# Graph layer with a routed feed-forward stage: logits from raw rows, slots in three rounds, longer fillers

**Trace summary.** The page is one execution under the profiler, slowest core; times in us unless marked ns, Lnnn a source line. Parts: engine busy times, 40 slices in busy tenths (PEclk is TensorE's granted clock), DMA queues, the critical chain, the costliest instruction groups (busy, mean ns, idle before and its releaser), DMA issues.

```text
span 948.7 us, 25299 instructions
## 1 busy us (share of the span) xinstructions
PE 856.0 (90%) x9781; PEld 609.8 (64%) x9781; DVE 607.2 (64%) x1681; ACT 258.7 (27%) x631; POOL 505.8 (53%) x510
## 2 busy tenths in 40 slices
PE   6799999999999879989999887987789999999994
PEld 6577676777667567656665665877335667776663
DVE  8678788887878888877887874232202445544434
ACT  3633233323322353123343311223002211112220
POOL 4277777777777777777777770000453233323211
PEclk9899999999999999999999987555799999999998
DMA  9436563333333333333333334013132333344200
GB/s 302 134 110 173 153 169 111 111 111 105 108 108 110 107 110 105 110 107 111 108 108 109 107 107 141 29 56 117 62 121 89 107 124 122 104 143 143 75 13 9
DMA packets 51155, 105.45 MB, mean 111 GB/s; under 512 B 12721, under 2 KB 32716, under 8 KB 48994
## 3 DMA queue, kind: packets, MB, share of 16 engines
q0 software_dynamic: 24240, 63.37, 23.1%
q1 hardware_dynamic: 24642, 39.20, 12.6%
q10 hardware_dynamic: 2160, 1.35, 0.5%
HBM read 88.48 MB, written 17.90 MB: 112 GB/s over the span
## 4 chain that ended last, share of the span: by engine, by line
PE 38%; POOL 37%; issue 13%; DVE 5%; DMA 4%; ACT 1%; DVEq 0%; POOLq 0%; SPq 0%; ACTq 0%
POOL w_sb L392 35%; PE ps L1366 12%; PE ps L1355 11%; DMA w_sb<-y_dram,idx_sb 3%; PE ps L1301 2%; POOL buf_dram L413 2%; PE ps L1084 2%; PE ps L1319 2%; PE ps L1310 2%; PE ps L1104 2%; PE ps L1137 1%; DVE region L746 1%; PE ps L1346 1%; PE ps L1131 1%; PE ps L1096 1%
## 5 line engine op out<-in xcount | busy, mean ns | idle before, releaser
L392 POOL DMA_INDIRECT w_sb<-y_dram,idx_sb x416 | 404.8, 973 | 154.4 <-issue 122.5
L746 DVE TENSOR_TENSOR region<-ps,w_sb 128x384 f32<-128x384 f32 x416 | 210.1, 546 | 0.0
L1163 PE MATMUL ps<-work,region 128*64 128x24 f32 x2496 | 203.0, 217 | 0.0
L1165 PE MATMUL ps<-work,region 128*64 128x24 f32 x2496 | 200.1, 212 | 0.0
L1165 PEld LDWEIGHTS ps<-work,region 128*64 128x64 f32 x2496 | 182.1, 139 | 0.0
L1163 PEld LDWEIGHTS ps<-work,region 128*64 128x64 f32 x2496 | 181.0, 139 | 0.0
L1160 PE MATMUL ps<-work,region 128*64 128x24 f32 x832 | 118.1, 221 | 42.3 <-DVE region L746 41.0
L1160 PEld LDWEIGHTS ps<-work,region 128*64 128x64 f32 x832 | 82.0, 138 | 86.2 <-DVE region L746 66.9
L1161 PE MATMUL ps<-work,region 128*64 128x72 f32 x832 | 136.8, 247 | 0.0
L742 DVE TENSOR_TENSOR region<-ps,w_sb 128x256 f32<-128x256 f32 x208 | 87.2, 419 | 75.3 <-DMA w_sb<-y_dram,idx_sb 69.4
L1137 PE MATMUL ps<-fc_sb,h_sb 64*128 64x256 f32 x832 | 123.2, 416 | 0.6 <-ACT h_sb L503 0.6
(11 more groups left out here) (186 smaller groups left out, 1136.9 us busy)
## 6 DMA issues: line engine op xcount, KB each, us to landing
w_sb<-in_w SPq DMA_DIRECT2D x8, 1024.0 KB
zT<-in_w SPq DMA_DIRECT2D x8, 1024.0 KB
w_sb<-y_dram,idx_sb POOLq DMA_INDIRECT x416
resid<-in_x SPq DMA_DIRECT2D x5, 640.0 KB, 10.0
y_dram<-region SPq DMA_DIRECT2D x25, 128.0 KB, 1.7
out<-resid SPq DMA_DIRECT2D x5, 640.0 KB, 3.3
buf_dram<-zeros SPq DMA_DIRECT2D x8, 387.0 KB
zT<-buf_dram SPq DMA_DIRECT2D x8, 387.0 KB, 5.2
```

What stands on the lines that cost most here:

```text
L392: pool.indirect_dma_start(xg[:, k, j, :], None, y_dram[:], bass.IndirectOffsetOnAxis(ap=idx_sb[:, g, j:j + 1], axis=0)).then_inc(rows_in[k ...
L746: last = V.tensor_tensor(prod[:, b, j, 128:512].rearrange("p (c a u) -> p c a u", c=3, a=2), bc(w[:, j, 128:256].rearrange("p (a u) -> p a ...
L1163: T.matmul(bank[0:64, c - 1], prod[:, b, j, c * P:c * P + 64], m[:, 0], start=False, stop=(j == GT - 1 and c == 3), skip_group_check=True)
L1165: last = T.matmul(bank[64:128, 3], prod[:, b, j, c * P + 64:(c + 1) * P], m[:, c], start=False, stop=(j == GT - 1 and c == 3), skip_group_ ...
```

**Timings so far.**

| what | value |
|---|---|
| time, median of 3 runs | 951.13 us (951.01 to 952.05) |
| time of the profiled execution | 950.69 us |
| span of the profiled execution | 948.7 us |
| mean granted TensorE clock, share of full speed | 0.927 |
| TensorE matmul busy | 856.0 us (90%) |
| VectorE busy | 607.2 us (64%) |
| ScalarE busy | 258.7 us (27%) |
| GpSimd busy | 505.8 us (53%) |

**Computes.**

```python
xn = layernorm(x)
x = x + gnn(xn, ...) + mix(xn[None], ...)[0]     # edge messages summed per node; linear attention
x = x + ffn(layernorm(x)[None], ...)[0]

# ffn, h of T = 3125 rows
logits = h @ gate_w + gate_b                     # E = 8 experts
probs = softmax(logits); idx = argmax(probs); prb = probs[idx]
one_hot = one_hot(idx, E)
pos = (cumsum(one_hot, axis=0) * one_hot).sum(-1) - 1
kept = pos < C                                   # C = 489 slots for each expert
buf[idx, pos] = h                                # rows over the capacity dropped
y = relu(buf @ w1 + b1) @ w2 + b2
out = x + y[idx, pos] * (prb * kept)
```

**Patch.**

- The gate's logits are formed from the raw row in `resid` instead of the normalized one: the gate's weights have their mean over the rows taken out once (two small matmuls into `gsum_ps` and two VectorE operations), and the product is multiplied by the row's inverse deviation afterwards. Transposes wait for `x2_ready` and run two tiles behind `lin2`, instead of five.
- The slots are found in three rounds of 10, 10 and 5 tiles. Ranks are summed in one PSUM bank: a base, matmuls of `ones` with the one-hot tiles for the tiles behind, and a triangular matmul. The scatters of a round start when its slots are there.
- The filler of 128 columns at each `lin2` is gone; `lin2` has three PSUM banks instead of four. Fillers of 512 columns are put into the last eight pairs of the edge stage, between its last two sums, and around the ranks; 18 instead of 36 stand before the experts.

The core of the diff (removed VectorE code is in the listing above):

```diff
+ROUNDS = ((0, 10), (10, 20), (20, 25))
...
+        def gate_bank(r):
+            return ps[:, (3, 6, 3)[r]]
...
-            pool.wait_ge(S["slots_ready"], 1)
             for t in range(NT):
+                for r, (t0, t1) in enumerate(ROUNDS):
+                    if t == t0:
+                        pool.wait_ge(S["slots_ready"], r + 1)
+                        pool.wait_ge(S["xl_ready"], t1)
                 pool.indirect_dma_start(buf_dram[:], bass.IndirectOffsetOnAxis(ap=scat_i[:, t:t + 1], axis=0),
                                         xl[:, t, :], None).then_inc(S["scattered"], 16)
...
-            def xl_transposed(t):
+            def x2_transposed(t):
                 act.wait_ge(S["xlT_ps"], t + 1)
                 if t >= 2:
                     act.wait_ge(S["gate_ps"], t - 1)
                 A.copy(xlT[:, t % 2], ps[:, 4 + t % 2, 0:256].rearrange("p (k c) -> p k c", k=2)).then_inc(S["xlT_sb"], 1)
+            def exponents(r):
+                t0, t1 = ROUNDS[r]
+                act.wait_ge(S["l_sub"], r + 1)
+                A.activation(rt[:, 1, t0 * E:t1 * E], rt[:, 0, t0 * E:t1 * E], ACT.Exp).then_inc(S["l_exp"], 1)
+
+            for t in range(TB):
+                x2_transposed(t)
             for g in range(NODE_TURNS):
                 tiles = slice(g * TB, (g + 1) * TB)
                 act.wait_ge(S["x2_var"], g + 1)
                 A.activation(ln_std[:, tiles], ln_var[:, tiles], ACT.Sqrt).then_inc(S["x2_std"], 1)
-                act.wait_ge(S["xl_scale"], g + 1)
                 for t in range(g * TB, (g + 1) * TB):
+                    if t + TB < NT:
+                        x2_transposed(t + TB)
+                    if t == g * TB:
+                        act.wait_ge(S["xl_scale"], g + 1)
                     normalized(t)
-                    if t % TB > 0:
-                        xl_transposed(t - 1)
-                xl_transposed(g * TB + TB - 1)
-
-            act.wait_ge(S["l_sub"], 1)
-            A.activation(rt[:, 1, :], rt[:, 0, :], ACT.Exp).then_inc(S["l_exp"], 1)
+                for r in range(len(ROUNDS) - 1):
+                    if (g + 1) * TB == ROUNDS[r][1]:
+                        exponents(r)
+            exponents(len(ROUNDS) - 1)
...
+            dve.wait_ge(S["gsum_ps"], 1)
+            for k in range(2):
+                V.scalar_tensor_tensor(gatew[:, k, :], ps[:, 5, 0:E], -1.0 / D, gatew[:, k, :], ALU.mult, ALU.add)
+            V.tensor_scalar(iota_m[:, 0:E], iota8, -float(E), None, ALU.add)
+            V.tensor_scalar(iota_m[:, E:2 * E], iota8, float(SLOTS), -1.0, ALU.mult, ALU.add).then_inc(S["slot_base"], 1)
...
+            def part(n, r):
+                t0, t1 = ROUNDS[r]
+                return rt[:, n, t0 * E:t1 * E].rearrange("p (t e) -> p t e", e=E)
+            def column(n, r):
+                return rcol[:, n, ROUNDS[r][0]:ROUNDS[r][1]]
+            def experts_chosen(r):
+                t0, t1 = ROUNDS[r]
+                n = t1 - t0
+                lg = logits[:, t0 * E:t1 * E].rearrange("p (t e) -> p t e", e=E)
+                dve.wait_ge(S["gate_ps"], t1)
+                V.tensor_tensor(lg, gate_bank(r)[:, 0:n * E].rearrange("p (t e) -> p t e", e=E), bc(ln_scale[:, t0:t1], 2, E),
+                                ALU.mult).then_inc(S["logits_read"], 1)
+                dve.wait_ge(S["logits_read"], r + 1)
+                link(V.tensor_tensor(lg, lg, bc(gateb_b[:], 1, n), ALU.add))
+                link(V.tensor_reduce(column(0, r), lg, AX.X, ALU.max))
+                V.tensor_tensor(part(0, r), lg, bc(column(0, r), 2, E), ALU.subtract).then_inc(S["l_sub"], 1)
+                dve.wait_ge(S["l_sub"], r + 1)
+                link(V.tensor_scalar(part(2, r), part(0, r), 0.0, None, ALU.is_ge))
+                link(V.tensor_tensor(part(3, r), part(2, r), bc(iota_m[:, 0:E], 1, n), ALU.mult))
+                link(V.tensor_reduce(column(3, r), part(3, r), AX.X, ALU.min))
+                hot_now = V.tensor_tensor(part(4, r), part(3, r), bc(column(3, r), 2, E), ALU.is_equal)
+                if t1 == NT:
+                    link(hot_now)
+                    hot_now = V.tensor_scalar(rt[:, 4, (NT - 1) * E:], rt[:, 4, (NT - 1) * E:], valid, None, ALU.mult)
+                hot_now.then_inc(S["hot_ready"], 1)
+            def slots_found(r):
+                t0, t1 = ROUNDS[r]
+                dve.wait_ge(S["hot_ready"], r + 1)
+                if t1 < NT:
+                    V.tensor_reduce(hsum[:, r, :], part(4, r).rearrange("p t e -> p e t"), AX.X, ALU.add).then_inc(S["hsum_ready"], 1)
+                dve.wait_ge(S["l_exp"], r + 1)
+                link(V.tensor_reduce(column(1, r), part(1, r), AX.X, ALU.add))
+                V.reciprocal(column(2, r), column(1, r))
+                dve.wait_ge(S["pre_ps"], r + 1)
+                V.tensor_tensor(part(9, r), ps[:, 7, t0 * E:t1 * E].rearrange("p (t e) -> p t e", e=E), part(4, r),
+                                ALU.mult).then_inc(S["pre_read"], 1)
+                dve.wait_ge(S["pre_read"], r + 1)
+                link(V.tensor_reduce(column(4, r), part(9, r), AX.X, ALU.add))
+                V.scalar_tensor_tensor(column(5, r), column(3, r), float(SLOTS), column(4, r), ALU.mult, ALU.subtract)
+                link(V.tensor_tensor(column(6, r), column(4, r), trash_row[:, t0:t1], ALU.subtract))
+                if t1 == NT:
+                    link(V.tensor_scalar(rcol[:, 6, NT - 1:NT], rcol[:, 6, NT - 1:NT], valid, None, ALU.mult))
+                link(V.scalar_tensor_tensor(column(7, r), column(5, r), -9.0 * SLOTS, column(6, r), ALU.is_gt, ALU.mult))
+                V.scalar_tensor_tensor(xl[:, t0:t1, D], column(5, r), -9.0 * SLOTS, column(2, r), ALU.is_gt, ALU.mult)
+                V.tensor_tensor(scat_i[:, t0:t1], column(7, r), trash_row[:, t0:t1], ALU.add).then_inc(S["slots_ready"], 1)
+            dve.wait_ge(S["om_added"], NT)
+            V.tensor_scalar(xl[:, :, D + 1:D + 2], trash_row.unsqueeze(2), -float(TRASH + SKIP), None, ALU.add)
+            for g in range(NODE_TURNS):
+                for t in range(g * TB, (g + 1) * TB):
+                    gnn_added(t)
+                    if g > 0 and t % TB == 0:
+                        x2_scales(g - 1)
+                r = g // 2 - 1
+                if g % 2 == 0 and r >= 0:
+                    experts_chosen(r)
+                x2_variance(g)
+                if g % 2 == 0 and r >= 0:
+                    slots_found(r)
+            experts_chosen(len(ROUNDS) - 1)
+            slots_found(len(ROUNDS) - 1)
...
+            pe.wait_ge(S["later_in"], 16 * 14)
+            for k in range(2):
+                last = T.matmul(ps[:, 5, 0:E], ones, gatew[:, k, :], start=(k == 0), stop=(k == 1))
+            last.then_inc(S["gsum_ps"], 1)
...
                 if h == 0 and i + 1 < EDGE_TURNS:
                     hidden(i + 1)
                 node_slot(p)
+                if p == OM_SLOT + NT:
+                    pe.wait_ge(S["om_squares"], NT)
+                if p >= OM_SLOT + NT:
+                    keep_busy(1, 7)
                 sums(2 * p)
+                if p == PAIRS - 1:
+                    keep_busy(2, 7)
                 sums(2 * p + 1)
-            keep_busy(4, 7)
+            keep_busy(2, 7)
...
+            pe.wait_ge(S["slot_base"], 1)
+            T.matmul(ps[:, 7, 0:NT * E].rearrange("p (t e) -> p t e", e=E), ones[0:1, :], bc(iota_m[0:1, E:2 * E], 1, NT),
+                     start=True, stop=False, skip_group_check=True)
-                if t >= 4:
-                    pe.wait_ge(S["x2_ready"], t - 3)
-                keep_busy(1, t % 4, P)
+                if t >= 3:
+                    pe.wait_ge(S["x2_ready"], t - 2)
-                        last = T.matmul(ps[64 * h:64 * h + 64, t % 4, c0:c0 + MUL], zT[:, b, nodes], wz[:, b, :], start=True, stop=True,
+                        last = T.matmul(ps[64 * h:64 * h + 64, t % 3, c0:c0 + MUL], zT[:, b, nodes], wz[:, b, :], start=True, stop=True,
-            def xl_transposes(t):
-                pe.wait_ge(S["xl_ready"], t + 1)
+            def x2_transposes(t):
+                pe.wait_ge(S["x2_ready"], t + 1)
-                    last = T.transpose(ps[:, 4 + t % 2, k * P:(k + 1) * P], xl[:, t, k * P:(k + 1) * P], ident)
+                    last = T.transpose(ps[:, 4 + t % 2, k * P:(k + 1) * P], resid[:, t, k * P:(k + 1) * P], ident)
-                g, j = divmod(t, TB)
-                if g >= 2 and j == 0:
-                    pe.wait_ge(S["logit_sb"], g - 1)
+                for r, (t0, t1) in enumerate(ROUNDS):
+                    if t == t0 and r >= 2:
+                        pe.wait_ge(S["logits_read"], r - 1)
+                    if t0 <= t < t1:
+                        out = gate_bank(r)[:, (t - t0) * E:(t - t0 + 1) * E]
-                    last = T.matmul(ps[:, 6 + g % 2, j * E:(j + 1) * E], xlT[:, t % 2, k, :], gatew[:, k, :], start=(k == 0), stop=(k == 1),
-                                    skip_group_check=True)
```

(72 more changed lines are left out.)

**After the run.** Faster: a run takes 5.3% less time than it did.

| what | before | after |
|---|---|---|
| time, median | 951.07 us (949.63 to 952.05, 4 runs) | 900.17 us (899.48 to 902.87, 4 runs) |
| ratio | | 0.9465, 95% interval 0.9452 to 0.9479 |
| time of the profiled execution | 950.69 us | 902.87 us |
| span of the profiled execution | 948.7 us | 900.9 us |
| mean granted clock | 0.927 | 0.962 |

What follows compares the result with a forecast made beforehand. It took TensorE at half clock to bound the gating stage, with serial work behind. Gains were 28 us at half clock (10 plus 18) or 50 us at full; expecting partly either, it predicted 916 us, within 896 to 934 us.

Steps and rivals of the forecast that it cites:

- The pace: Gating stage: TensorE sets the pace, 2.95 us a tile, busy all the time at a granted clock of 0.50.
- The filler: Gating stage: taking the fillers out saves 25 times 0.63 us, or 16 us.
- The clock, the step that failed: Gating stage: runs partly at either clock level, since it lost the clock before even with fillers in every tile.
- the sum at half clock: Gating stage and its end at clock 0.50: gain of 10 us in the stage and 18 us at its end, 28 us.
- The prediction's other sum: Gating stage with clock staying full: TensorE 1.2 us a tile, VectorE's turns take over, estimated gain 50 us.
- The hand-over in the middle: Middle of the gating stage: an added hand-over between VectorE and TensorE, about 6 us by estimate.
- The end: Behind the last statistics: last slots some 25 us later, about 9 of 30 us of scatters behind them; gain 18 us.
- The longer edge fillers: End of the edge stage: the longer edge tail is worth nothing at either clock level.

**Why the prediction was right in direction and range, and short by 16 us.**

The main cause of the 50.9 us is the order of the gating stage: transposes of raw rows take out a wait of TensorE, and with it the loss of its clock there. The kernel before normalized a row before it transposed it, so at the first group of five tiles TensorE stood idle for 3.2 us; the granted clock went from 1.00 to 0.50, the 1.2 GHz level, and all of the stage but the first six `lin2` ran there, at 2.95 us a tile. With transposes of the raw row the idle time at that place is 0.6 us and the clock stays at 1.00 for the first 18 `lin2`, a tile each 1.33 us. Three runs show it. With the raw-row order alone (one round of slots, old edge fillers, the filler at `lin2` kept) the kernel took 918.8 us, 32.4 us less than before, and its stage ran at 1.00. With 3.35 us of idle time put into the changed kernel at the old place it took 918.4 us instead of 900.2 us and ran at 0.50 from there to the first ranks. With only the filler at `lin2` taken out of the kernel before it took 938.9 us and stayed at 0.50.

In the kernel with the raw-row order alone, the time from the first `lin2` to the end of the last is 38.7 us instead of 69.1 us; 7.7 us of that are waits for normalized rows that are gone, the rest is the faster pace. The rest of the 50.9 us came in two smaller parts: without the filler at `lin2` and with the longer edge fillers that kernel took 904.6 us, 14.3 us less, and with three rounds 900.2 us, 4.4 us less again.

- **The pace.** That TensorE at half clock sets the stage's pace was right, and so was the direction. It was not busy all the time, though: up to the last `lin2` it waited four times for normalized rows, 7.7 us in all.
- **The filler.** The prediction booked 25 times 0.63 us, 16 us, for the filler's removal. Alone it brought 12.3 us: the fillers took only 14.5 us, since the first six ran at full clock with 0.42 us each, and the waits for normalized rows, the one behind the last `lin2` with them, grew from 10.7 to 12.6 us.
- **The clock, the step that failed.** The prediction held that the stage would run partly at either level, since it had lost the clock before even with fillers in every tile. Partly at either level is how it ran (18 `lin2` at 1.00, seven at 0.50), but the reason was wrong: it puts the loss down to how much the tiles do. The 3.2 us of idle time stand in the trace of before, ended by the first normalized row, which is the wait that the change takes away; the raw-row kernel kept the clock with the fillers and without. So the price of that wait was missed: the stage from its first `lin2` to its last statistics gave 23.0 us, where the sum at half clock had 10 us. The prediction's other sum, 50 us for a stage wholly at full clock, meets the measured 50.9 us by luck: the stage was not at full clock to its end, a tile took 1.33 us instead of 1.2 us, and from 590.9 to 602.1 us the chain of waits holds TensorE alone, not VectorE, which was to take over.
- **The hand-over in the middle.** The stop in the stage for the first round's slots, fillers and rank matmuls and then VectorE's answer, was put at 6 us and measured 5.9 us (602.1 to 608.0 us). It costs more than itself: TensorE is idle at its end for 1.8 us, the clock falls, and the last seven tiles cost 2.33 instead of 1.33 us. With one round of slots the clock stayed at 1.00 to the end, and the stage's `lin2` took 31.2 us instead of 44.1 us.
- **The end.** The last slots were expected 25 us behind the last statistics, with 9 us of scatters behind them; the end would then give 18 us. It gave 24.9 us. The slots came after 15.2 us (626.84 to 642.05 us; fillers and ranks ran at full clock again from 632 us on), but the scatters did not wait for them. The slots of the second round started them at 636.06 us, 9.2 us behind the statistics, and from there 15 scatters ran back to back, 17.7 us up to the start of the last one's landing (653.78 us). So not the last slots but the second round's set the end, a path that the prediction did not have.
- **The scatters.** With all scatters held back behind the last slots the changed kernel took 917.4 us, so starting them early is worth 17 us (one run). The three rounds that allow it cost 12.9 us in the stage. What is left of them is small: one round took 904.6 us (ratio 0.9517, 0.95 to 0.9534) against 900.2 us (0.9465, 0.9452 to 0.9479).
- **The longer edge fillers.** They were called worth nothing; with the old ones back the kernel took 904.0 us, 3.8 us more, and its first `lin2` began 2.8 us later. From 572 to 578 us, at the end of the edge stage, the clock stood at 0.50 in the kernel before and at 1.00 in the changed one. The intervals of the two ratios only just part (0.948 and 0.9479), so the size is rough.

The Trainium skill says in "TensorE: Matmul & The Clock Gate", Part 1, that "the default state is throttled, and activity releases the throttle". The traces agree in part: the clock came back from 0.50 to 1.00 while fillers ran (628.84 to 632.05 us of the changed kernel), but not while TensorE was busy with the stage's own matmuls, 10.00 of 10.00 us from 610 to 620 us before and after, at 0.50 both times.

What stays open: why the stage's matmuls hold the clock at 1.00 but do not bring it back from 0.50. For the hand-over in the middle it is not shown either that its idle time is what loses the clock: the kernel with one round took the ranks and fillers out of there as well, and in the edge stage of the changed kernel an idle time of 2.0 us (104.6 to 106.6 us) left the clock at 1.00. No kernel with three rounds and a hand-over without idle time was tried; that it would have both the early scatters and the fast stage is a guess.

**What to carry to other kernels.**

Where a stage runs at the low clock, look for the stretch just ahead of the fall in which TensorE did nothing, and for the wait that ended it: the order that takes that one wait out brought 32 us (some 4 us of them behind the stage) with the tiles as heavy as before, while making the tiles lighter and leaving the wait brought 12 us. A split that starts later work early has to be priced with the idle time that its hand-over puts in: here three rounds won 17 us and gave 13 us back in the stage.

**What the runs showed of the hardware that was not expected.**

In the gating stage 1.8 us, 3.2 us and 3.35 us of idle TensorE were each followed by a clock of 0.50, while 0.6 us left it at 1.00. The length of the idle time does not settle it: 2.0 us in the edge stage of the changed kernel (104.6 to 106.6 us) left it at 1.00 too. In the changed kernel it came back while two fillers of 512 columns ran after the last gate (628.84 to 632.05 us): the clock is 0.50 from 628 to 630 us, 0.62 from 630 to 632 us and 1.00 from there on.

VectorE stood still while GpSimd cleared scratch. In the kernel with the idle time put in, these two lines of VectorE's timeline lie under the second memset (584.42 to 586.95 us):

```profile
585.00 1.97 DVE L987 TENSOR_SCALAR region<-mv 128x5 f32<-128x5 f32 x1
585.08 1.89 DVE L976 SCALAR_TENSOR_TENSOR resid<-ps,node_a_sb,resid 128x256 f32<-128x256 f32 x1
```

The first takes 0.17 us and the second 0.48 us elsewhere. The Trainium skill says in "GPSIMD Engine Reference", section 8, that GpSimd shares its SBUF interfaces with VectorE, with contention for VectorE instructions in a 2-port mode or with two SBUF inputs; these lines show two VectorE instructions that end with the memset, and not which of the two conditions held. TensorE's wait there ended with the memset, not with VectorE.
